# Gated cross-attention block with routed experts, one Trainium2 core: the first two units' max scores spread one pair to an output from the middle of the second batch on

**Trace summary.** How to read it: one execution, slowest core, us unless ns; L and a number is a source line. 1 busy time by engine, 2 the same in 40 slices (tenths; PEclk the granted TensorE clock), 3 DMA queues, 4 the chain that set the end, 5 groups by cost and what they waited for, 6 DMA issues and landing times.

```text
span 790.1 us, 14121 instructions
## 1 busy us (share of the span) xinstructions
PE 756.9 (96%) x4819; PEld 462.7 (59%) x4820; DVE 452.4 (57%) x678; ACT 412.4 (52%) x832; POOL 236.4 (30%) x277
## 2 busy tenths in 40 slices
PE   8999989999999999999999989999999999999992
PEld 3555434333433435334353435655999999999992
DVE  3559787777788676887768115833443333433330
ACT  2553377776666675776756872111344444344430
POOL 3875341311122121221113221276023232232322
PEclk9999999999999999999999999999999999999997
DMA  5986672234432234441330017296233332323321
GB/s 166 274 249 167 184 212 81 76 101 102 109 94 56 69 91 110 102 100 44 79 92 3 10 56 265 62 345 200 62 47 48 52 47 47 47 47 48 49 44 20
DMA packets 60192, 80.08 MB, mean 101 GB/s; under 512 B 8816, under 2 KB 47472, under 8 KB 60144
## 3 DMA queue, kind: packets, MB, share of 16 engines
q1 hardware_dynamic: 52560, 69.58, 31.8%
q0 software_dynamic: 7152, 9.34, 7.4%
q10 hardware_dynamic: 432, 0.53, 0.2%
HBM read 49.86 MB, written 29.56 MB: 101 GB/s over the span
## 4 chain that ended last, share of the span: by engine, by line
PE 79%; DVE 12%; issue 3%; ACT 2%; POOL 1%; DMA 1%; DVEq 0%; POOLq 0%; ACTq 0%
PE ps L1436 18%; PE ps L1298 11%; PE ps L1282 10%; DVE maxes L774 9%; PE ps L1444 8%; PE ps L1263 7%; PE ps L1456 7%; PE ps L1237 4%; PE ps L1465 4%; PE ps L1336 2%; PE ps L1312 2%; PE ps L1266 1%; PE ps L1425 1%; ACT arena L589 1%; PE ps L1187 1%
## 5 line engine op out<-in xcount | busy, mean ns | idle before, releaser
L774 DVE TENSOR_REDUCE maxes<-ps 128x2 f32<-128x1024 f32 (+3 forms) x256 | 252.7, 1022 | 76.6 <-PE ps L1266 41.0
L589 ACT ACTIVATE arena<-ps 128x512 f32<-128x512 f32 (+3 forms) x512 | 239.7, 519 | 94.3 <-PE ps L1282 90.9
L1282 PE MATMUL ps<-arena 98*128 98x512 bf16 (+3 forms) x512 | 168.7, 343 | 4.2 <-ACT arena L589 3.4
L1263 PE MATMUL ps<-arena 96*128 96x512 bf16 (+3 forms) x512 | 156.2, 340 | 7.2 <-DVE maxes L774 7.0
L1436 PEld LDWEIGHTS ps<-arena,V 128*128 128x128 f32 x1248 | 145.2, 192 | 1.9
L1436 PE MATMUL ps<-arena,V 128*128 128x128 f32 x1248 | 145.5, 275 | 0.0
L1282 PEld LDWEIGHTS ps<-arena 98*128 98x128 bf16 x512 | 48.5, 97 | 139.7 <-ACT arena L589 122.2
L1298 PE MATMUL ps<-arena 128*32 128x512 f32 (+3 forms) x1024 | 115.9, 524 | 2.6 <-issue 1.2
L1167 POOL DMA_INDIRECT out<-arena x39 | 60.6, 1553 | 171.9 <-ACT arena L686 169.0
L937 DVE SCALAR_TENSOR_TENSOR arena<-arena,ps 128x512 f32<-128x512 f32 x39 | 26.8, 688 | 108.2 <-ACT arena L680 108.2
L1113 POOL TENSOR_SCALAR_AFFINE_SELECT arena<-arena 128x512 f32<-128x512 f32 x64 | 40.6, 634 | 135.0 <-ACT arena L589 134.5
(11 more groups left out here) (147 smaller groups left out, 729.3 us busy)
## 6 DMA issues: line engine op xcount, KB each, us to landing
stacks<-arena SPq DMA_DIRECT2D x32, 384.0 KB, 3.1
arena<-stacks SPq DMA_DIRECT2D x64, 192.0 KB, 3.5
arena<-in_We SPq DMA_DIRECT2D x24, 512.0 KB, 7.7
arena<-stacks SPq DMA_DIRECT2D x64, 128.0 KB, 3.4
arena<-routed_rows SPq DMA_DIRECT2D x39, 129.0 KB, 2.1
arena<-stacks SPq DMA_DIRECT2D x64, 64.0 KB, 3.6
routed_rows<-pad SPq DMA_DIRECT2D x9, 387.0 KB, 4.5
out<-arena SPq DMA_DIRECT2D x16, 128.0 KB, 3.1
```

Of the source, the lines that this page charges most:

```text
L589: act.activation(prob[:, v % 4, h, q0:SEQ], ps[:, b_bank(b, g, h)[0], q0:SEQ], ACT.Exp, scale=SCALE).then_inc(exp_done, 1)
L774: dve.tensor_reduce(maxes[:, r, y, 2 * pair:2 * pair + 2, qt], ps[:, slot:slot + 2, 0:keys], AX, ALU.max).then_inc(a_maxed, 1)
L1263: mm = pe.matmul(ps[:, slot + s, 0:keys], stk[0:ROWS, g, 2 * y, h, P * qt:P * qt + P], stk[0:ROWS, g, 2 * y + 1, h, 0:keys], start=True, s ...
L1282: pe.matmul(ps[:, bank, q0:SEQ], stk[0:STACKED, g, 2 * y + 1, h, P * j:P * j + P], stk[0:STACKED, g, 2 * y, h, q0:SEQ], start=True, stop=T ...
```

**Old kernel.**

- median of 3 runs: 793.38 us (790.93 to 793.97)
- profiled execution: 791.86 us, span 790.1 us
- TensorE matmul busy: 756.9 us (96%)
- VectorE busy: 452.4 us (57%)
- ScalarE busy: 412.4 us (52%)
- GpSimd busy: 236.4 us (30%)
- granted TensorE clock, mean: 0.993
- chain that ended last: TensorE 79%, VectorE 12%

**Reference program.**

```python
def attention(h, c):            # h = layernorm(x), 16 heads of 16 dims
    q, k, v = heads(h @ Wq + bq), heads(h @ Wk + bk), heads(h @ Wv + bv)
    y = softmax(causal(q @ k.T * scale)) @ v
    qc, kc, vc = heads(h @ Wcq + bcq), heads(c @ Wck + bck), heads(c @ Wcv + bcv)
    y = y + softmax(qc @ kc.T * scale) @ vc
    return y @ Wp + bp
x = x + tanh(g_xattn) * attention(layernorm(x), ctx)
x = x + tanh(g_ffn) * moe(layernorm(x))     # one shared and 8 routed experts, top 2
```

**Change tried.** The 32 pairs of the first two units are done one behind each output from output 6 of the second batch (batch number 1) on, two behind outputs 10 and 11 of the third; before, they stood two behind each of outputs 2 to 9 of the third batch (unit 0) and of the fourth (unit 1). TensorE waits for the whole stack of a unit ahead of the output that has its first pair. The first group's stack is issued on SyncE ahead of the second batch's first store, where before it was ahead of its fourth. Layernorm statistics of the fourth batch, the tanh of the gates and the three small products of VectorE move into the second batch. GpSimd clears and fills the value tile ahead of the last split's low part, and ScalarE makes that split's middle part behind the first four exponentials. The operations themselves are the same.

```diff
+        AHEAD = [(1, i) for i in range(6, 12)] + [(2, i) for i in (*range(12), 10, 11)] + [(3, i) for i in range(12)]
+        AHEAD.sort()
         def units_ahead(b, i):
-            return (2 * (i - 2), 2 * (i - 2) + 1) if b >= BATCH - 2 and 2 <= i < 10 else ()
+            return [(n // 16, n % 16) for n, place in enumerate(AHEAD) if place == (b, i)]
...
 # SyncE
-                    if b and n == (3 if b == 1 else 1):
+                    if b and n == (0 if b == 1 else 1):
                         for rr in range(SPLIT_RING):
                             sp.wait_ge(parts_out[rr], parts_written(NSPLIT, rr))
                         load_stack(0, b - 1)
...
 # ScalarE, projections_batch
+                    if (b, i) == (1, 6):
+                        act.wait_ge(row_params_in, 16)
+                        act.activation(tanh_g[:], gates_g, ACT.Tanh).then_inc(tanh_ready, 1)
...
-            middle_part(NSPLIT * BATCH - 1)
-            act.wait_ge(row_params_in, 16)
-            act.activation(tanh_g[:], gates_g, ACT.Tanh).then_inc(tanh_ready, 1)
...
 # ScalarE, attention_batch
+                        if first and (g, v) == (0, 0):
+                            middle_part(NSPLIT * BATCH - 1)
...
 # VectorE, projections_batch
-                    if i == 2 and not last:
+                    if i == 2 and b < 2:
                         first_stats(b + 1)
+                    if (b, i) == (1, 5):
+                        first_stats(3)
+                    if (b, i) == (1, 8):
+                        shares()
...
-                    for k in units_ahead(b, i):
-                        unit_max(b - 2, b - 2, k)
+                    for u, k in units_ahead(b, i):
+                        unit_max(u, u, k)
...
+            def shares():
+                dve.wait_ge(value_biases_in, 16)
+                dve.tensor_tensor(value_bias[:], value_biases[:, 0], value_biases[:, 1], ALU.add).then_inc(value_bias_ready, 1)
+                dve.wait_ge(tanh_ready, 1)
+                dve.tensor_scalar(tbp[:], rowb[:, 2], tanh_g[:, 0:1], None, ALU.mult).then_inc(tbp_ready, 1)
+                dve.tensor_scalar(ffn_c[:], tanh_g[:, 1:2], 0.5 / (1 + TOPK), None, ALU.mult).then_inc(ffn_c_ready, 1)
...
 # VectorE, behind the projections: the three operations of shares() are taken out
...
 # GpSimd
+            def clear_values():
+                pool.wait_ge(mm_done, BATCH * len(OUTPUTS))
+                pool.memset(vaug, 0.0).then_inc(vaug_clear, 1)
+                pool.wait_ge(vaug_clear, 1)
+                pool.memset(vaug[:, :, :, :, HD:HD + 1], 1.0).then_inc(vaug_clear, 1)
+                pool.wait_ge(vaug_clear, 2)
+                pool.wait_ge(value_ready, BATCH * NVALUE)
...
             for s in range(NSPLIT * BATCH):
+                if s == NSPLIT * BATCH - 1:
+                    clear_values()
+                    stage_values(0, 0)
...
 # GpSimd, behind the splits: the lines of clear_values() and stage_values(0, 0) are taken out
...
 # TensorE, projections_batch
-                    if b == BATCH - 2 and i == 2:
-                        pe.wait_ge(stack_in[0], STACK_DMAS)
-                    if last and i == 2:
-                        pe.wait_ge(stack_in[1], STACK_DMAS)
+                    for u in range(2):
+                        if (u, 0) in units_ahead(b, i):
+                            pe.wait_ge(stack_in[u], STACK_DMAS)
...
-                    for k in units_ahead(b, i):
-                        score_unit(b - 2, 0, b - 2, k)
+                    for u, k in units_ahead(b, i):
+                        score_unit(u, 0, u, k)
```

More of the change, by code:

```diff
@@ L340, in part @@
             return p if t % 2 == 0 else 2 - p
+        AHEAD = [(1, i) for i in range(6, 12)] + [(2, i) for i in (*range(12), 10, 11)] + [(3, i) for i in range(12)]
+        AHEAD.sort()
+        assert len(AHEAD) == 32
         def units_ahead(b, i):
-            return (2 * (i - 2), 2 * (i - 2) + 1) if b >= BATCH - 2 and 2 <= i < 10 else ()
+            return [(n // 16, n % 16) for n, place in enumerate(AHEAD) if place == (b, i)]
         def key_tile(v):
@@ L852, in _ @@
                 projections_batch(b, b == BATCH - 1)
[L853 to L858, removed]
             attention_batch(0, True, False)
@@ L1042, in _, with stage_values @@
             pool.wait_ge(rstd_step, 2)
+            def clear_values():
[5 more added lines that the diff above has]
+                pool.wait_ge(value_ready, BATCH * NVALUE)
+            def stage_values(b, g):
+                pool.wait_ge(av_done, AV0 + 8 * (G * b + g) - 8)
+                pool.tensor_copy(vaug[:, g % 2, :, :, 0:HD], V[:, b, :, :, G * HD * g:G * HD * (g + 1)].rearrange(
+                    "p y j (h d) -> p (y j) h d", h=G)).then_inc(v_staged, 1)
             for s in range(NSPLIT * BATCH):
+                if s == NSPLIT * BATCH - 1:
+                    clear_values()
+                    stage_values(0, 0)
                 if s % NSPLIT == 1 and s // NSPLIT + 1 < BATCH:
@@ L1058, in _ @@
                     pool.wait_ge(ones_rows, s // 3 + 1)
[L1059 to L1064, removed]
             def add_types(b, g):
@@ L1083, in second_rstd @@
                 pool.tensor_tensor(r_b, r_b, minus_half[:].to_broadcast([P, QT]), ALU.pow).then_inc(rstd2_step, 1)
[L1085 to L1088, removed]
             def attention_batch(b, first, last):
@@ L1116, in attention_batch @@
                         second_rstd(b)
-            stage_values(0, 0)
             attention_batch(0, True, False)
```

**Estimate beforehand.** TensorE was taken to bound the kernel. A 6 us wait for the stack plus 1.5 us of lower clock, less 5.5 us gained, made 2 us more: 795.5 us, range 789.5 to 801 us.

**After the run.**

| | before | after |
|---|---|---|
| median | 792.68 us (4 runs, 790.93 to 793.97) | 799.69 us (4 runs, 798.94 to 800.12) |
| profiled execution | 791.86 us, span 790.1 us | 799.8 us, span 798.1 us |
| TensorE matmul busy | 756.9 us | 758.1 us |

What follows compares the result with a forecast made beforehand.

Steps and rivals of the forecast that it cites:

- the likeliest case: Whole kernel: 795.5 us, 2 us more, counted as no change by half a per cent; chance 0.51.
- the way to a slower end that was named: Second batch: loads land at 49 us, TensorE waits 7.5 us, clock halves for some four outputs; about 801 us.
- The two side cases: Stack loads landing at 45.5 us with the clock holding, 791 us; or at 49 us with the clock halved, about 801.
- The wait for the stack: Output 6, second batch: loads start near 38.5 us, end near 47.5; TensorE stands idle for about 6 us.
- The lower clock behind it: After TensorE's gap in the second batch: a partly lower clock adds 1.5 us, an estimate.
- VectorE's waits: Outputs with two pairs behind them: TensorE waits about 3.5 us for VectorE's reduces; nearly all of it should go.
- The start of attention: TensorE waits 1.35 us for ScalarE there; with this work and VectorE's small products moved away, 2 us gained.

**Why the time came out at the slow end of the prediction.**

The main cause of the loss: TensorE now asks for the first group's stack (the bf16 parts that the scores read, brought back from DRAM by twelve loads) in the middle of the second batch, at about 42 us, and the stack lands at 48.3 us. TensorE stands idle for 6.4 us, and the output behind the wait takes 3.37 us at the lower clock instead of 1.9. With only the early load and this wait put into the kernel before, it took 803.02 us against 793.26; with the load put back where it was and the pairs (each the score matmuls of two heads and one reduce of VectorE) started later, but every other part of the change kept, 792.22 us against 793.94, no measurable difference.

The prediction had the time at 795.5 us, no change by half a per cent, as the likeliest case, with 789.5 to 801 as its range. It came out at 799.69 us, inside the range, but 0.9% slower than before and so not in the likeliest class; slower had a chance of 0.33. That it still lies in the range is in part luck: the way to a slower end that was named was a wait of 7.5 us and a lower clock for four outputs, and what happened was losses near the forecast and gains that did not come. The two side cases were also added up loosely: a wait of 3.8 us with no loss of clock gives 791.7 us by the forecast's own terms (793.4 + 3.8 - 5.5) and not 791, and a wait of 7.5 us with four outputs at half the clock, 1.8 us more for each, gives some 802.6 (793.4 + 7.5 + 7.2 - 5.5) and not 801. Step by step:

- **The wait for the stack: right.** It put the loads' start near 38.5 us, their end near 47.5, and the wait at 6 us. They started at 39.4 and ended at 48.3, and the wait was 6.4 us. What carried this step was the queue's order: the stack can be read only once the first batch's last store, issued at 35.4 us, has landed, and the twelve loads then take 8.9 us.
- **The lower clock behind it: right in kind; the size of 1.5 us, for which no row was given, came out in part by luck.** From 46 to 51 us the granted clock was 0.50, the lower of the two levels (1.2 GHz instead of 2.4), and from 52 us on it was 1.00. The four matmuls behind the wait took 3.37 us, against 1.88 for the next output's four: 1.5 us. With 28 matmuls of constants in the gap the clock stayed at 1.00 and the four took 1.99 us. With the change's last split put back where it was before, a wait of 6.62 us was followed by two slow outputs, which cost about 3.0 us. The Trainium skill (TensorE: Matmul & The Clock Gate, section on HAM oscillation) says that a wait for a DMA can re-throttle TensorE, so that the work behind it starts cold; the traces with the wait and the one with the gap filled agree.
- **VectorE's waits: too large a gain.** It expected nearly all of 3.5 us back. TensorE's waits for the reduces between 35 and 145 us fell from 3.9 to 1.7 us, so 2.2 us came. Spreading the pairs did what was argued for 60 to 110 us, where TensorE is busy 39.8 of 40 us in four windows of 10 us (9.81, 10.00, 10.00 and 10.00) and 9.45 in the fifth, from 80 to 90 us; but the three products of VectorE that moved into the second batch made a new wait of 1.0 us there, a side effect that the prediction had counted only where they were taken away.
- **The start of attention: the step that failed.** It expected 2 us back, since ScalarE and VectorE have less to do there. ScalarE's wait of 1.35 us did go. But TensorE then came to the next wait in line, for the first unit's max rows (its row maxima, read back from DRAM), 1.2 us, whose issue stands in SyncE's program behind the fourth batch's stores and the third group's stack. From the end of the projections' work to the first product with the values it takes 7.0 us (110.9 to 117.9) instead of 6.6 (105.1 to 111.65), 0.4 us more. And the last split, delayed behind the clearing of the value tile, holds up the stores, the last stack and with them the second unit's max rows, for which the second group of heads waits 1.35 us; with the last split put back this second wait was gone (798.11 us, no difference from the change by the times alone). Instead of 2 us less it is 1.75 us more.

The sum with the measured terms: TensorE comes to the output behind the wait 6.6 us later than before (48.31 for 41.69), and 6.6 + 1.5 - 2.2 + 0.4 + 1.35 is 7.65 us. The traces stand 7.55 us apart in the second group of attention, and the medians 7.0 us. The forecast's sum had 7.5 us of losses, right to within 0.6 us, and 5.5 us of gains, of which half a microsecond was left.

Moving the pairs alone would not have cured it. With the load still early and the pairs all in the third and fourth batch the kernel took 795.24 us against 793.26: the loads then held up the second batch's first store, ScalarE waited 3.6 us for its buffer and TensorE 2.7 us. So the early load costs time by the stores that it holds up, too; in the change TensorE's own wait stands in that time, and ScalarE shows no wait for a store.

**What to carry to other kernels.**

Before work is moved forward to even out an engine, find when its data can land at the earliest, from the trace's issue and landing times, and put the first user behind that; here the room for six more pairs in the second batch was bought with 6.4 us of a stopped TensorE. A batch of loads put forward in an in-order queue also puts back every store behind it, so look at who waits for those stores' buffers. And when a wait is taken away, look for the wait next in line (here the max rows) before the gain is counted.

**What the runs showed of the hardware that was not expected.**

The lower clock behind a gap lasted differently long in kernels that have nearly the same order there. Behind a wait of 6.37 us, in the change, the matmuls of one output took 1.5 us more. Behind one of 6.66 us, in the kernel before with the early load and the wait, eight matmuls took 3.0 us more (6.63 us for 3.60), and behind one of 6.62 us, in the change with its last split put back, two outputs lost about as much. Why is not shown; each figure is from one execution. Behind a gap of 2.71 us, with the load early and the pairs later, the clock was lower too: the rows behind it took 2.08 and 2.61 us for 1.03 and 1.88, and the window from 52 to 57 us has a granted clock of 0.66. It was not forecast that so short a wait, in place of the one that had been moved away, would cost 1.8 us of clock beside its own length.
